# Tokens' expert weights copied over the partitions by DMA instead of by a TensorE matmul, in a mixture-of-experts layer on one core

### What does this kernel compute?

```python
D, F, E, TOP_K = 128, 64, 64, 8          # T = 4096 tokens
xf = x.reshape(T, D)
shared = silu(xf @ Ws_up) @ Ws_down
aff = xf @ centroids.T
_, idx = jax.lax.top_k(aff + expert_biases, TOP_K)
w = sigmoid(jnp.take_along_axis(aff, idx, axis=1))
w = w / (jnp.sum(w, axis=-1, keepdims=True) + 1e-08)
cw = jnp.zeros((T, E)).at[jnp.arange(T)[:, None], idx].add(w)
h = silu(jnp.einsum('td,edf->etf', xf, W_up))
y = jnp.einsum('etf,efd->etd', h, W_down)
routed = jnp.einsum('etd,te->td', y, cw)
out = layernorm(x + shared + routed)
```

### Which lines change?

The seventh matmul, its selection matrix and the half-precision split of the weights go. The weights `cw`, transposed in single precision, are stored to DRAM (`cw_dram`, one row per expert, 4096 tokens). For each pair and half one DMA reads two rows of 2048 tokens (8 KB each) 64 times each into `cb`, 128 partitions x 2048, in three buffers; `weigh` multiplies by `cb` in SBUF. Partitions now alternate between the two experts (row `f` of expert `e` on partition `2 f + e`), so the expert weights are loaded and split in that order. The PSUM banks that are freed let `up` use four banks in place of two. The loops of the expert stage are unrolled on all engines, and the shared expert comes first in each half, where it came last.

```diff
         x_hi = sb("x_hi", [128, T], f32r)
         x_lo = sb("x_lo", [128, T], f32r)
-        cw_t = sb("cw_t", [128, T], f16)
+        cw_t = sb("cw_t", [64, 2, 512])
+        cb = sb("cb", [128, 3, 2048])
...
+        def unit(v):
+
+            half, r = divmod(v, U_HALF)
+            return half, r // 4 - 1, r % 4, half * (E // 2) + r // 4 - 1
+
+        def units_of_pairs(n):
+
+            return 0 if n <= 0 else (n - 1) // (E // 2) * U_HALF + ((n - 1) % (E // 2) + 2) * 4
...
-            def load_pair(half, pair, par, first):
-                if not first:
-
-                    sp.wait_ge(w_split, half * (E // 2) + pair - 1)
-                    sp.wait_ge(cb_full, (half * (E // 2) + pair - 1) * 4)
-                sp.dma_start(w_raw[:, par, :], a["w_pairs"][ds(pair, 1), :, :].rearrange("a p n -> p (a n)")
-                             ).then_inc(w_ld[par], 16)
-                sp.dma_start(w_sel[:, par, :], a["select"][ds(pair, 1), :, :].rearrange("a p n -> p (a n)")
-                             ).then_inc(w_ld[par], 16)
-
-            for half in range(2):
-                load_pair(half, 0, 0, half == 0)
-                load_pair(half, 1, 1, half == 0)
-                with sp.Fori(1, E // 4) as j:
-                    for par in range(2):
-                        load_pair(half, 2 * j + par, par, False)
+            def load_pair(n):
+
+                p, par = n % (E // 2), n % 2
+                if n >= 2:
+                    sp.wait_ge(w_split, n - 1)
+                sp.dma_start(w_raw[:, par, 0:128], a["w_pairs"][p, :, 0:128]).then_inc(w_ld[par], 16)
+                sp.dma_start(w_raw[:, par, 128:256],
+                             a["w_pairs"][p, :, 128:256].rearrange("(e f) n -> f e n", e=2)).then_inc(w_ld[par], 16)
+
+            def load_weights_of_tokens(n):
+
+                half, p = divmod(n, E // 2)
+                if n >= 3:
+                    sp.wait_ge(hw_done, units_of_pairs(n - 2))
+                sp.dma_start(cb[:, n % 3, :],
+                             cw_dram[2 * p:2 * p + 2, 2048 * half:2048 * half + 2048].rearrange("(o e) t -> o e t", o=1)
+                             .to_broadcast([F, 2, 2048])).then_inc(cb_ld[n % 3], 16)
+
+            def cw_to_dram(c):
+                sp.wait_ge(cwt_sb, c + 1)
+                if c % 4:
+                    sp.wait_ge(cw_out[c // 4], 16 * (c % 4))
+                sp.dma_start(cw_dram[:, 512 * c:512 * c + 512], cw_t[:, c % 2, :]).then_inc(cw_out[c // 4], 16)
+
+            load_pair(0)
+            load_pair(1)
+            for c in range(4):
+                cw_to_dram(c)
+            sp.wait_ge(cw_out[0], 16 * 4)
+            for n in range(3):
+                load_weights_of_tokens(n)
+            for c in range(4, N_CHUNK):
+                cw_to_dram(c)
+            sp.wait_ge(cw_out[1], 16 * 4)
+            for n in range(2, E):
+                load_pair(n)
+                if n >= 3:
+                    load_weights_of_tokens(n)
...
-                    pe.wait_ge(cw_split, n + 1)
+                    pe.wait_ge(cw_done, n + 1)
                     if n >= 2:
                         pe.wait_ge(cwt_sb, n - 1)
                     for t in range(4):
-                        last = nc.tensor.transpose(ring_a[:, n % 2, 64 * t:64 * t + 64].bitcast(f16),
-                                                   cw_half[:, n % 2, t, :], identh[:, :])
+                        last = nc.tensor.transpose(ring_a[0:E, n % 2, 128 * t:128 * t + 128], cw[:, n % 2, t, :],
+                                                   ident32[:, :])
                     last.then_inc(cwt_full, 1)
...
-            def up(half, pair, par, q, skip):
...
+            def up(v):
+
+                half, p, q, n = unit(v)
...
                     else:
-                        pe.wait_ge(up_split, half * (E // 2) + pair + 1)
-                if not skip:
-
-                    pe.wait_ge(hw_done, unit - 1)
+                        pe.wait_ge(up_split, n + 1)
+                if v >= 4:
+                    pe.wait_ge(h_act, v - 3)
                 tok = half * (T // 2) + 512 * q
                 for m, (w, x) in enumerate(((hi, x_hi), (hi, x_lo), (lo, x_hi))):
-                    last = nc.tensor.matmul(ring_b[:, q % 2, :], w, x[:, tok:tok + 512], start=m == 0, stop=m == 2)
+                    last = nc.tensor.matmul(banks[:, v % 4, :], w, x[:, tok:tok + 512], start=m == 0, stop=m == 2)
                 last.then_inc(h_full, 1)
-                if pair is not None:
-                    nc.tensor.matmul(ring_u[:, q % 2, :], w_sel[:, par, :], cw_t[:, tok:tok + 512],
-                                     start=True, stop=True).then_inc(cb_full, 1)
...
+            def down(v):
...
+                pe.wait_ge(lo_done, v + 1)
                 for m, (w, h) in enumerate(((hi, hid_hi), (lo, hid_hi), (hi, hid_lo))):
-                    last = nc.tensor.matmul(acc[:, q, :], w, h[:, q, :], start=start and m == 0, stop=stop and m == 2)
+                    last = nc.tensor.matmul(acc[:, q, :], w, h[:, v % 4, :], start=p < 0 and m == 0,
+                                            stop=p == E // 2 - 1 and m == 2)
                 last.then_inc(dn_done, 1)
...
+            for v in range(UNITS + DOWN_LAG):
+                if v < UNITS:
+                    up(v)
+
+                q = v - (U_HALF + 1)
+                if 0 <= q < 4:
+                    finish(0, q)
+                if v >= DOWN_LAG:
+                    down(v - DOWN_LAG)
             for q in range(4):
                 finish(1, q)
...
-                n = c - 3
-                if 0 <= n < N_CHUNK:
-                    act.wait_ge(cw_done, n + 1)
-                    if n >= 2:
-                        act.wait_ge(cwt_full, n - 1)
-                    nc.scalar.copy(cw_half[:, n % 2, :, 0:E], cw[:, n % 2, :, :]).then_inc(cw_hi_done, 1)
                 n = c - 4
                 if n >= 0:
                     act.wait_ge(cwt_full, n + 1)
-                    nc.scalar.copy(cw_t[:, 512 * n:512 * n + 512], ring_a[:, n % 2, 0:256].bitcast(f16)
-                                   ).then_inc(cwt_sb, 1)
-
...
+                    if n >= 2:
+                        act.wait_ge(cw_out[(n - 2) // 4], 16 * ((n - 2) % 4 + 1))
+                    nc.scalar.copy(cw_t[:, n % 2, :], ring_a[0:E, n % 2, 0:512]).then_inc(cwt_sb, 1)
+
+
+            def gate(v):
+
+                act.wait_ge(h_full, v + 1)
+                if v >= 2:
+                    act.wait_ge(hw_done, v - 1)
+                nc.scalar.activation(hid[:, v % 2, :], banks[:, v % 4, :], ACT.Silu).then_inc(h_act, 1)
+
+            def high(v):
+                act.wait_ge(hw_done, v + 1)
+                if v >= 4:
+                    act.wait_ge(dn_done, v - 3)
+                nc.scalar.copy(hid_hi[:, v % 4, :], hid_w[:, v % 2, :]).then_inc(hi_done, 1)
...
+            for v in range(UNITS + 1):
+                if v < UNITS:
+                    gate(v)
+                if v:
+                    high(v - 1)
+
+                q = v - U_HALF
+                if 0 <= q < 4:
+                    take_acc(0, q)
+                if q == 10:
                     std_dev(2, slice(0, 16))
-                    units(half, U_HALF + 8, 8, False, True)
-                with act.Fori(1 + half, E // 4) as j:
-                    units(half, half * U_HALF + 8 * j, 8, False)
-                units(half, half * U_HALF + 2 * E, 4, False)
-                high((half + 1) * U_HALF - 1, 3, False)
+                if 14 <= q < 18:
+                    if q == 14:
+                        act.wait_ge(rstd_done, 3)
+                    norm(q - 14)
...
-            def weigh(unit, cb, q):
-
-                dve.wait_ge(h_act, unit + 1)
-                if cb is None:
-                    nc.vector.tensor_copy(hid_w[:, q % 2, :], hid[:, q % 2, :]).then_inc(hw_done, 1)
+            def weigh(v):
+
+                half, p, q, n = unit(v)
+                dve.wait_ge(h_act, v + 1)
+                if v >= 2:
+                    dve.wait_ge(lo_done, v - 1)
+                if p < 0:
+                    nc.vector.tensor_copy(hid_w[:, v % 2, :], hid[:, v % 2, :]).then_inc(hw_done, 1)
                 else:
-                    dve.wait_ge(cb_full, cb + 1)
-                    nc.vector.tensor_tensor(hid_w[:, q % 2, :], ring_u[:, q % 2, :], hid[:, q % 2, :], ALU.mult
-                                            ).then_inc(hw_done, 1)
-
-            def low(unit, q):
-                dve.wait_ge(hi_done, unit + 1)
-                nc.vector.tensor_tensor(hid_lo[:, q, :], hid_w[:, q % 2, :], hid_hi[:, q, :].bitcast(f32),
+                    if q == 0:
+                        dve.wait_ge(cb_ld[n % 3], 16 * (n // 3 + 1))
+                    nc.vector.tensor_tensor(hid_w[:, v % 2, :], cb[:, n % 3, 512 * q:512 * q + 512], hid[:, v % 2, :],
+                                            ALU.mult).then_inc(hw_done, 1)
+
+            def low(v):
```

(199 more changed lines are left out.)

### What does the profiler show before the change?

The page is one execution under the profiler, slowest core; times in us unless marked ns, Lnnn a source line. Parts: engine busy times, 40 slices in busy tenths (PEclk is TensorE's granted clock), DMA queues, the critical chain, the costliest instruction groups (busy, mean ns, idle before and its releaser), DMA issues. The chain is left out here.

```text
span 1305.3 us, 25429 instructions
## 1 busy us (share of the span) xinstructions
PE 1142.7 (88%) x7816; PEld 579.7 (44%) x7816; DVE 1060.0 (81%) x1976; ACT 919.0 (70%) x1741; POOL 407.9 (31%) x583
## 2 busy tenths in 40 slices
PE   4455799988999889999899986599999998999995
PEld 2221233333333333333333323367777765777773
DVE  1454799999999889999899966878878888887887
ACT  3243688876888668888588886566666677666665
POOL 4241533322333223323123322523333322333330
PEclk8767899998999889999899998799999999999998
DMA  6856134322434232433233000000010000000021
GB/s 174 196 130 114 36 83 93 83 64 65 93 77 89 60 80 67 97 77 81 53 86 69 32 23 31 1 21 25 25 26 27 26 17 21 25 25 25 25 57 32
DMA packets 66133, 79.34 MB, mean 61 GB/s; under 512 B 19572, under 2 KB 51188, under 8 KB 65524
## 3 DMA queue, kind: packets, MB, share of 16 engines
q1 hardware_dynamic: 66044, 78.20, 24.7%
HBM read 60.87 MB, written 16.78 MB: 59 GB/s over the span
## 5 line engine op out<-in xcount | busy, mean ns | idle before, releaser
L1046 DVE CUSTOM_DVE_ANT_0 junk<-ring_a,corr_add_sb 128x1024 bf16<-128x1024 f32 x512 | 603.4, 1221 | 108.2 <-PE ring_a L606 85.7
L908 ACT ACTIVATE probs<-banks 128x512 f32<-128x512 f32 x1024 | 538.0, 603 | 160.7 <-PE banks L636 160.4
L1307 POOL TENSOR_TENSOR probs<-probs,corr_mul_sb 128x256 f32<-128x256 f32 x256 | 186.9, 730 | 503.0 <-ACT probs L908 502.4
L636 PE MATMUL banks<-stack 60*128 60x128 bf16 (+3 forms) x1792 | 314.5, 293 | 16.6 <-DMA stack<-max_rows 10.8
L652 PE MATMUL banks<-probs,v_stage 128*32 128x512 f32 x2048 | 280.3, 621 | 8.7 <-issue 6.2
L636 PEld LDWEIGHTS banks<-stack 60*128 60x128 bf16 x1792 | 127.6, 95 | 297.6 <-ACT probs L908 242.7
L971 ACT ACTIVATE hid<-banks 128x512 f32<-128x512 f32 x264 | 157.9, 598 | 130.9 <-PE banks L773 130.9
L593 PE MATMUL ring_a<-stack 58*128 58x512 bf16 x512 | 201.1, 395 | 54.8 <-DVE row_max L1046 42.0
L1204 DVE TENSOR_TENSOR hid_w<-banks,hid 128x512 f32<-128x512 f32 x256 | 177.3, 693 | 86.5 <-ACT hid L971 82.3
L606 PE MATMUL ring_a<-stack 58*128 58x128 bf16 (+2 forms) x1280 | 203.2, 257 | 0.0
L1209 DVE TENSOR_TENSOR hid_lo<-hid_w,hid_hi 128x512 fp32r<-128x512 f32 x264 | 183.2, 694 | 0.1
(11 more groups left out here) (114 smaller groups left out, 969.4 us busy)
## 6 DMA issues: line engine op xcount, KB each, us to landing
stack<-k_dram SPq DMA_DIRECT2D x31, 288.0 KB
u_dram<-part_raw SPq DMA_DIRECT2D x32, 256.0 KB, 2.7
w_raw<-in_w_pairs SPq DMA_DIRECT2D x64, 128.0 KB, 2.0
stack<-k_dram SPq DMA_DIRECT2D x32, 192.0 KB
stack<-q_dram SPq DMA_DIRECT2D x30, 192.0 KB
corr_add_sb<-in_corr_add SPq DMA_DIRECT2D x64, 64.0 KB, 3.7
part_raw<-u_dram SPq DMA_DIRECT2D x64, 64.0 KB
stack<-in_k_rows SPq DMA_DIRECT2D x32, 120.0 KB
```

Source lines behind the costliest of these rows:

```text
L636: last = nc.tensor.matmul(banks[:, entry % 3, 128 * lo:128 * lo + width], stack[64 * kh:64 * kh + ROWS_B, n % 3, kc:kc + 128], stack[64 * ...
L908: nc.scalar.activation(probs[:, s % NP_SLOTS, i, :], banks[:, b_entry["st", s, i] % 3, :], ACT.Exp).then_inc(st_free, 1)
L1046: nc.vector.tensor_tensor_reduce(out=junk[:, entry % 2, :], in0=ring_a[:, entry % 2, :], in1=corr_add[:, h, 896 - 128 * qt:896 - 128 * qt ...
L1307: nc.gpsimd.tensor_tensor(blk, blk, mul, ALU.mult).then_inc(diag_done, 1)
```

### How long did it take before?

| | us |
|---|---|
| time, median of 3 runs (lowest to highest) | 1307.9 (1307.19 to 1310.53) |
| time of the profiled execution | 1307.06 |
| its span in the profile | 1305.3 |
| TensorE busy in the span | 1142.7 |
| VectorE busy | 1060.0 |
| ScalarE busy | 919.0 |
| GpSimd busy | 407.9 |

### What did the forecast say?

TensorE was taken to bound the expert stage at 1.40 us a unit; 1307.9 - 60 gives 1248 us, with 2 us from routing set against waits for copies. Range 1237 to 1290 us.

### Faster or slower?

Run time went down by 1.5%.

| | before | after |
|---|---|---|
| time, median (lowest to highest), us | 1308.12 (1307.19 to 1310.53) | 1288.66 (1286.12 to 1290.32) |
| span of the profiled execution, us | 1305.3 | 1286.1 |
| first `up` matmul of the expert stage, us from the span's start | 847.89 | 852.53 |
| from there to the end of the span, us | 457.4 | 433.6 |

The ratio is 0.9847, with a 95% interval of 0.9825 to 0.9868: the kernel became 1.5% faster, where 4.6% had been forecast. Of the span's 19.2 us, the expert stage gave 23.8, and 4.6 were lost before it began.

The account below looks back on a forecast made before the run.

Parts of the forecast that it names:

- what the matmul is worth: Expert stage: one of seven TensorE matmuls, about 0.233 us, leaves each of 256 routed units, saving 60 us.
- that TensorE stays the limit: Expert stage: VectorE's multiplications follow at 1.33 us, below TensorE's new round of 1.40 us, so TensorE still paces, by little.
- the second operand moves from PSUM to SBUF; I expect the same duration: VectorE's multiplication in the expert stage: reading its second operand from SBUF was to leave its duration unchanged.
- the end of routing: Between GpSimd's multiplication and the transposes the half-precision split goes: about 2 us once, set against waits for first copies.
- the transfers: Expert stage copies and expert weights need 211 GB/s; full DMA rate some 218 to 245 GB/s, so they barely fit.
- the slow end that it feared: Expert stage: 64 reads of the same rows reach only 160 GB/s, losing 55 us, ending near 1363 us; slower 0.14.

### Why the forecast gain of 60 us shrank to 19

**The main cause.** The change moved the second operand of VectorE's multiplication from PSUM to SBUF, so that both VectorE instructions of a unit, the multiplication by the tokens' weights and the subtraction that makes the low part, read two operands from SBUF. GpSimd splits each pair's expert weights with four instructions that read SBUF too, and VectorE now left it only pauses of some 0.1 us between such instructions. About twice a pair a GpSimd instruction was under way when VectorE's subtraction started, and the subtraction took 0.94 to 0.99 us in place of 0.68. All subtractions together took 215.1 us after the change. With GpSimd's splits left out after the first two pairs they took 180.8, that is 34.3 us less, and the kernel took 1253.65 us in place of 1288.66. With the splits kept and only the multiplication's second operand read from PSUM again, they took 185.8 us and the kernel 1259.48. With the copies' traffic taken away instead, they took 215.0 us and the kernel 1289.55.

The Trainium skill states this in "SBUF — State Buffer", section "Who interferes with whom": a VectorE instruction with two SBUF inputs contends with a GpSimd instruction that reads SBUF, one with at most one SBUF input, outside the 2-port performance modes, does not, and issue order decides who blocks. The traces agree: GpSimd's 128x128 subtraction took 0.46 us inside a multiplication that read PSUM and 0.89 us beside one that read SBUF alone, and VectorE's own subtraction went from 0.68 to 0.95 us when it came second.

The sum closes: the expert stage could have become 58 us shorter, 34 of them went to the subtractions, and 4.6 were lost before the stage began, which leaves the 19 us measured.

**Right: what the matmul is worth.** The prediction took one of seven matmuls out of 256 units at 0.233 us each, 60 us. With the splits left out, a unit took 1.39 us in place of 1.63, and the expert stage 399.5 us (from 851.5 us to the span's end at 1251.0) in place of the 457.4 of the kernel before. The 58 us were there to be had.

**Wrong: that TensorE stays the limit.** The prediction put VectorE's limit at 1.33 us a unit, below the 1.40 us of TensorE's six matmuls. It read the 1.33 from two multiplications at 853.23 and 854.56 us in the kernel before. In that stretch GpSimd did nothing, as its next row there shows:

```profile
856.66 0.74 POOL L1335 CAST w_hi<-w_raw 128x128 fp32r<-128x128 f32 x1 [10.11 <-DMA w_sel<-in_select]
```

A limit read there holds only without GpSimd. After the change VectorE set the pace in the steady stage: 1.40 us a unit where GpSimd did not hold it up, 1.66 to 1.69 where it did, 1.54 in the mean, and TensorE waited for its subtraction. Even without GpSimd the 1.33 was too low: between the end of a subtraction and the next multiplication VectorE paused 0.09 to 0.11 us after the change, with the splits or without, against 0.04 us in the stretch that was read. Why is open. So VectorE, at 1.38 to 1.40 us, had next to nothing to spare against TensorE's 1.40. The sum shows it too: the 34.3 us that the subtractions took more came back almost whole, 34.1 us of the stage, when the splits were left out (433.6 - 399.5). Without the splits TensorE's matmuls followed each other without a break, with VectorE close behind.

**Wrong: "the second operand moves from PSUM to SBUF; I expect the same duration".** This put the price of the move at nothing, and it is the step that failed. The multiplication did keep 0.69 us. What the move cost stood in another instruction, the subtraction (34.3 us in all), and in another engine, GpSimd, whose 128x128 subtraction went from 0.75 to 0.87 us in the mean of the page. The collision was already visible in the kernel before: 31 subtractions took between 0.70 and 0.90 us, and GpSimd's 128x128 subtraction up to 0.96 us in place of 0.46. No cost showed there: VectorE idled some 0.34 us a unit waiting for ScalarE's SiLU, and its multiplication, which read PSUM, left GpSimd 0.6 us a unit.

**Wrong, by size: the end of routing.** The prediction saw 2 us gained, since the half-precision split went, and set that against waits for the first copies. The wait that came was another and larger: the last stores of the weights were issued behind 3 MB of copies, ScalarE's last two copies out of PSUM came 6.0 and 5.5 us after their blocks were ready, since they waited for these stores, and the stage began 4.6 us later than before. With the stores issued first, the kernel took 1283.81 us, and the ratio to the kernel before fell from 0.9847 to 0.9795.

**Right in its verdict, too dark in its price: the transfers.** From 196 GB/s at eight to nine tenths of the DMA engines' time the prediction put the full rate at 218 to 245 GB/s and feared that the copies would not keep up. In the steady stage the DMA engines moved 192 GB/s at 0.53 of their time; an estimate from this (192 / 0.53) is some 360 GB/s at all of it. With the stores issued first, they did move 291 GB/s, at 0.80 of their time, between 848 and 860 us. Without the splits, when the units ran faster, they moved 211 GB/s at 0.61 and no unit waited. The slice that the prediction used holds the attention's packets, of 1.5 KB in the mean; that their size is the reason is not shown. The reads of the same rows 64 times each cost the units no wait, and neither did the unrolled programs: without the splits they ran at TensorE's full pace.

The Trainium skill says in "SBUF — State Buffer", section "Who interferes with whom", that DMA never contends with a compute engine. The run without copies agrees as far as VectorE's subtraction goes, with 121 of them above 0.90 us at 22 GB/s and 121 at 192 GB/s.

**Inside the range by luck.** The measured 1288.7 us lies 1.3 us below the upper end of the stated range, 1290 us, but no cause that the prediction names accounts for the 34 us that the subtractions took: the slow end that it feared came from transfers, and with the copies taken away the kernel was no faster (1289.55 us).

### What carries over to other kernels?

Before an operand moves from PSUM to SBUF, count for each VectorE instruction how many operands it then reads from SBUF, and look at what GpSimd does at the same time: here 0.28 us twice a pair undid more than half of the gain. When a matmul is taken off the engine that sets the pace, read the next engine's limit in a stretch in which every other engine does its steady work, and not where one of them happens to stand still. Small stores that a chain waits for are issued ahead of large copies that can wait.

### What did the runs show of the hardware that was not expected?

- One GpSimd instruction of 128x128 single precision that was under way when a 128x512 VectorE subtraction on SBUF started lengthened it by 0.26 to 0.30 us, and GpSimd's own subtraction was lengthened from 0.46 to 0.89 us; a multiplication of the same size with one operand in PSUM stayed at 0.69 us with GpSimd beside it, and GpSimd's at 0.46 us.
- A copy of two DRAM rows of 8 KB to 64 partitions each (1 MB) landed in 4.9 us after its issue, and a stream of them, with the expert weights, ran at 192 GB/s with 0.53 of the DMA engines' time.
- A store of 128 KB, which landed in 2.3 us in the median, landed 9.9 us after its issue behind three such copies, and the copy out of PSUM that waited for it came 6.0 us late.
